# Row maxima of attention scores from 64-row matmuls, the two heads of a pair in turn

## The chip, the cores and the metric

The kernel runs on one core of one Trainium2 chip. The metric is the time on the device in microseconds (us), the median over the runs of a kernel. A core has five engines: TensorE (PE in the rows, its weight loads PEld), VectorE (DVE), ScalarE (ACT), GpSimd (POOL) and the sync engine (SP), which here only issues DMAs. They run side by side and wait for each other by counting semaphores.

## The reference

One transformer block on x of 8 batches, 512 tokens and 128 features: layer norm with shift and scale, attention with 16 heads of 64 features, a gated residual, then a mixture of 8 experts (top 2). The part around the change is the attention of one batch:

```python
q = (h @ Wq).reshape(b, s, 16, 64)
k = (h @ Wk).reshape(b, s, 16, 64)
v = (h @ Wv).reshape(b, s, 16, 64)
bias = transpose(rel_bias[buckets], (2, 0, 1))[None]
scores = einsum('bqhd,bkhd->bhqk', q, k) * 0.25 + bias
attn = softmax(scores, axis=-1)
out = einsum('bhqk,bkhd->bqhd', attn, v).reshape(b, s, 16 * 64) @ Wo
```

The softmax over the keys subtracts for each query a value near its row's maximum. That value only has to be near: what is subtracted cancels when the row is divided by its sum.

## The kernel before, in words

All of the attention comes first (tiles of the maxima start from 73.4 to 1042.5 us of the profiled span), the experts after it. The attention goes through the 8 batches, and in each through 8 pairs p of heads (h = 0 and 1). One pass of the loop, a slot, handles three pairs at once, in an order written out by hand for every engine in a function `slot` of its own:

- pair p itself: the row maxima are transposed (L885), the scores with keys on the partitions are made (L909 the high part, L921 the low parts with the bias far from the diagonal and the maxima), VectorE adds the bias near the diagonal (`near_bias`, L725) and ScalarE takes the exponential (`exponentials`, L595);
- pair p-1: the weighted values (L938, four steps kt) and the sums of the row (`denominators`, L952);
- pair p+1: its row maxima. TensorE makes eight tiles of scores with queries on the partitions (`maxima_scores`, L901), each 128 queries by 512 keys, into two PSUM banks MX[:, 0] and MX[:, 1] by turns, and VectorE adds the bias and takes the maximum of each row (`row_maxima`, L714: a search of 0.7 us and a short instruction that writes the result out and raises the semaphore mx_found);
- pair p+2: keys and queries are projected (L874 to L876), split into a high and a low half, and placed by SP with DMAs (`place_pair`).

The operands of the tiles lie on all 128 partitions. For head h, kab[..., h, 0, :] holds the high half of the keys on the 64 partitions `rows(h)` and the low half on the other 64, and qa[..., h, :] holds the high half of the queries twice. So a matmul over 128 partitions adds high times high and high times low.

A tile i of the maxima waits for what it needs: tile 0 for the semaphore a0_placed (the DMAs of head 0), the first tile of head 1 for a1_placed (those of head 1), and each tile from the third on for mx_found of the tile two before it, whose bank it writes again. TensorE takes its instructions in the order of the program, so an instruction that waits holds all that stand behind it. `place_pair` issues the copies in the order: keys high of head 0 and 1, keys low, then the queries' high half, twice for head 0 and twice for head 1 (L472, L473), so head 1 is last.

The values are multiplied in fp32 with 64 output columns for each head, both heads at once in the two column halves of the array (L938; L952 likewise). All other matmuls of a slot use the full array.

Of the kernel before, what the change touches and what calls it, by code (L numbers as in the profile page):

```python
# [21 lines left out]
P = 128  # L22
# [3 lines left out]
NT = S // P  # L26
# [105 lines left out]
def attention(nc, ps, x, wq, wk, wv, wo, rel_bias, cT, wmod, onehot, pick, ident, flip,  # L132
              x1_dram, line_dram, line_bf_dram, far_dram, g_attn, g_ffn, modT, stats2, eye):
    with ExitStack() as ctx:
        def sb(name, shape, dt=F32):
            return ctx.enter_context(nc.sbuf_tensor(name, shape, dt))
# [18 lines left out]
        kab = sb("kab", [P, 2, 2, 2, S], F32R)  # L155
        qa = sb("qa", [P, 2, 2, S], F32R)
# [63 lines left out]
        def stream_sem(name, per_batch):  # L220
            s = sem(name)
            counted.append((s, per_batch))
            return s
# [18 lines left out]
        mx_mm = stream_sem("mx_mm", 8 * NP)  # L242
# [23 lines left out]
        ST, MX = ps[:, 0:4, :], ps[:, 4:6, :]  # L266
# [4 lines left out]
        def rows(h):  # L271

            return slice(DK * h, DK * h + DK)
# [4 lines left out]
        def at(b, per_batch, c):  # L278

            return (b + 1) * per_batch + c  # L280
# [9 lines left out]
        with nc.Block() as block:  # L290
# [375 lines left out]
            def _(dve):  # L666
# [38 lines left out]
                def row_maxima(b, p, tiles):  # L705

                    for i in tiles:
                        h, t = i // NT, i % NT
                        if i == 0:
                            dve.wait_ge(max_t_mm, at(b, NP, p))  # L710
                        dve.wait_ge(mx_mm, at(b, 8 * NP, 8 * p + i + 1)).then_inc(maxima_begun, 1)
                        off = (NT - 1 - t) * P
                        at_h = DK * (1 - h) + t
                        nc.vector.tensor_tensor_reduce(  # L714
                            out=MX[:, i % 2, :], in0=MX[:, i % 2, :],
                            in1=bias_qk[:, (2 * p + h) % H, off:off + S], scale=1.0, scalar=-3.0e38,
                            op0=ALU.add, op1=ALU.max,
                            accum_out=row_max[:, t, at_h:at_h + 1]).then_inc(mx_found, 1)
# [116 lines left out]
            def _(pe):  # L835
                def transpose_tokens(b):

                    pe.wait_ge(xn_ready, at(b, 1, 1))
                    pe.wait_ge(q_lo_ready, at(b, NP, 0))
                    for t in range(NT):  # L840
                        ins = nc.tensor.transpose(MISC[:, t * P:(t + 1) * P], xn[:, t, :], eye[:, :])
                    ins.then_inc(xt_done, 1)
# [25 lines left out]
                def project_queries(b, p):  # L868
                    pe.wait_ge(k_lo_ready, at(b, NP, p + 1))
                    project(p, 1)  # L870
# [8 lines left out]
                def transpose_maxima(b, p):  # L879

                    pe.wait_ge(mx_found, at(b, 8 * NP, 8 * (p + 1)))
                    if p == 1:
                        pe.wait_ge(v_copied, at(b, 2 * NT, 2 * NT - 1))
                    for t in range(NT):
                        ins = nc.tensor.transpose(MX[0:MROWS, 0, t * P:(t + 1) * P], row_max[:, t, :], eye[:, :])  # L885
                    ins.then_inc(max_t_mm, 1)

                def maxima_scores(b, p, tiles):

                    for i in tiles:  # L890
                        h, t = i // NT, i % NT
                        if i == 0:
                            pe.wait_ge(a0_placed, at(b, 64 * NP, 64 * (p + 1)))
                            pe.wait_ge(m_placed, at(b, H, 2 * p))
                        if i == 1 and p == 2:
                            pe.wait_ge(v_copied, at(b, 2 * NT, 2 * NT))
                        if i == NT:
                            pe.wait_ge(a1_placed, at(b, 64 * NP, 64 * (p + 1)))
                        if i >= 2:
                            pe.wait_ge(mx_found, at(b, 8 * NP, 8 * p + i - 1))  # L900
                        nc.tensor.matmul(MX[:, i % 2, :], qa[:, p % 2, h, t * P:(t + 1) * P],  # L901
                                         kab[:, p % 2, h, 0, :], start=True, stop=True).then_inc(mx_mm, 1)

                def scores_a(b, p, u):

                    h, kt0 = u // 2, 2 * (u % 2)
                    pe.wait_ge(p_ready, at(b, 4 * NP, 4 * p + u - 1))
                    for kt in (kt0, kt0 + 1):
                        nc.tensor.matmul(ST[:, kt, :], kab[:, p % 2, h, 0, kt * P:(kt + 1) * P],  # L909
                                         qa[:, p % 2, h, :], start=True, stop=False)  # L910

                def scores_b(b, p, u):

                    h, kt0 = u // 2, 2 * (u % 2)
                    if u == 0:
                        pe.wait_ge(b_placed, at(b, 64 * NP, 64 * (p + 1)))
                        pe.wait_ge(m_placed, at(b, H, 2 * p + 1))
                    if u == 2:
                        pe.wait_ge(m_placed, at(b, H, 2 * p + 2))
                    for kt in (kt0, kt0 + 1):  # L920
                        ins = nc.tensor.matmul(ST[:, kt, :], kab[:, p % 2, h, 1, kt * P:(kt + 1) * P],  # L921
                                               qb[:, p % 2, h, :], start=False, stop=True)
                    ins.then_inc(st_mm, 1)
# [5 lines left out]
                def weighted_values(b, p, kt):  # L929

                    if kt == 0:
                        pe.wait_ge(p_ready, at(b, 4 * NP, 4 * (p + 1)))
                        pe.wait_ge(o_ready, at(b, NP, p))
                        if p == 0:
                            pe.wait_ge(v_copied, at(b, 2 * NT, 2 * NT))
                    for h in range(2):
                        n = (2 * p + h) % H
                        ins = nc.tensor.matmul(PV[rows(h), :], v_sb[:, kt, n * DK:(n + 1) * DK],  # L938
                                               probs[:, p % 2, h, kt, :], start=kt == 0, stop=kt == NT - 1)
                    if kt == NT - 1:  # L940
                        ins.then_inc(pv_mm, 1)
# [23 lines left out]
                def slot(b, p, outputs=True, ahead=True, project=True, prior=True, following=True):  # L965
                    transpose_maxima(b, p)
                    if p == 6 and project:
                        transpose_tokens(b + 1)
                    scores_a(b, p, 0)
                    scores_a(b, p, 1)  # L970
                    scores_b(b, p, 0)
                    scores_b(b, p, 1)
                    if outputs:
                        weighted_values(b, p - 1, 0)
                    if ahead:
                        maxima_scores(b, p + 1, (0, 1))
                    if p == 1 and prior:
                        pe.wait_ge(q_lo_ready, at(b, NP, 3))
                        output_projection(b - 1)
                    scores_a(b, p, 2)  # L980
                    scores_b(b, p, 2)
                    if ahead:
                        maxima_scores(b, p + 1, (2,))
                    if outputs:
                        denominators(b, p - 1, project)
                    if ahead:
                        maxima_scores(b, p + 1, (3,))
                    scores_a(b, p, 3)
                    scores_b(b, p, 3)
                    if project:  # L990
                        project_keys(b, p + 2)
                    if ahead:
                        maxima_scores(b, p + 1, (4, 5))
                    if outputs:
                        weighted_values(b, p - 1, 1)
                    if ahead:
                        maxima_scores(b, p + 1, (6,))
                    if outputs:
                        weighted_values(b, p - 1, 2)
                    if ahead:  # L1000
                        maxima_scores(b, p + 1, (7,))
                    if project:
                        project_queries(b, p + 2)
                    if outputs:
                        weighted_values(b, p - 1, 3)
                    if p == 0:
                        values(b)
# [9 lines left out]
                for n in range(2 * H):  # L1017
                    if n >= 2:
# [4 lines left out]
                                     start=True, stop=True).then_inc(qk_flip, 1)  # L1023
                pe.wait_ge(in_kq, 16)
                pe.wait_ge(gates_read, 1)
                for h in range(H):
                    if h >= 4:
                        pe.wait_ge(kq_done, h - 3)
                    nc.tensor.matmul(ps[:, h % 4, 0:BANDW], flip_sb, bias_kq[:, h, :],
                                     start=True, stop=True).then_inc(kq_flip, 1)  # L1030
# [17 lines left out]
                for p in range(NP):  # L1048
                    pe.wait_ge(o_ready, at(B - 1, NP, NP - 1 if p < NP - 1 else NP))
                    for t in range(NT):  # L1050
                        ins = nc.tensor.matmul(ST[:, t, 0:D], o_sb[:, p, t * P:(t + 1) * P], wo_sb[:, p, :],
                                               start=p == 0, stop=p == NP - 1)
# [547 lines left out]
```

## Time and profile before

| | us |
|---|---|
| median of three runs | 1365.51 (1365.2 to 1368.71) |
| the profiled execution, its own time | 1367.01 |
| its span | 1364.7 |
| TensorE busy | 1232.0 (90%) |
| VectorE busy | 963.4 (71%) |
| GpSimd busy | 709.4 (52%) |
| ScalarE busy | 658.9 (48%) |
| weight loads of TensorE | 730.8 (54%) |

The profile is one execution. Its page gives the busy time of each engine and a view of 40 slices; behind it stand views that can be asked for a stretch: groups of instructions by line, a timeline, waits, and the landing times of DMAs. In the timeline an instruction's length runs from its issue to the modelled arrival of its result, and instructions of one kind that follow each other are merged into a row with their count. Matmuls overlap in it, so the cost of one in a stream is the distance from its start to the next one's start, not its length.

### The profile page before, as it was taken

What the parts mean: (1) busy time and instruction counts of PE and PEld (TensorE: products, weight loads), DVE (VectorE), ACT (ScalarE), POOL (GpSimd) and SP (SyncE); (2) the same over time, 40 slices, a digit from 0 to 9 for tenths busy, and PEclk for the clock granted to TensorE, in tenths of its full rate; (3) what the DMA queues carried; (4) which work ended last, traced back from release to release, by engine and by line L of the source; (5) the groups of instructions that cost most, each with busy time, mean ns of one, the idle gap of its engine ahead of it and who ended that gap; (6) DMA issues with size and microseconds to landing.
All of it is one profiled execution on the core that took longest, in us unless ns stands there. A gap on an engine that the chain in (4) does not pass through costs nothing. (4 is left out here: it accounts for less than half of the span.)

```text
span 1364.7 us, 20262 instructions
## 1 busy us (share of the span) xinstructions
PE 1232.0 (90%) x5660; PEld 730.8 (54%) x5660; DVE 963.4 (71%) x2528; ACT 658.9 (48%) x1060; POOL 709.4 (52%) x470
## 2 busy tenths in 40 slices
PE   4789999999999999999999999999998665299991
PEld 1354446445544644464455446445643454299991
DVE  5568885887788588858867885887687455266665
ACT  3535554556455455545554554555455111144440
POOL 1026654665566465736555654666467077444441
PEclk9689999999999999999999999999999755599996
DMA  7644543555354355435544452645352431222226
GB/s 205 214 95 96 122 115 73 140 117 120 95 119 113 76 142 119 111 88 130 121 96 118 110 125 63 152 101 133 84 132 48 147 118 51 61 62 67 64 62 196
DMA packets 111956, 150.19 MB, mean 110 GB/s; under 512 B 16492, under 2 KB 56316, under 8 KB 111768
## 3 DMA queue, kind: packets, MB, share of 16 engines
q1 hardware_dynamic: 107528, 139.99, 41.5%
q0 software_dynamic: 4320, 8.92, 1.9%
q8 instruction: 49, 0.80, 0.2%
q14 instruction: 59, 0.48, 0.1%
HBM read 34.59 MB, written 14.56 MB: 36 GB/s over the span
## 5 line engine op out<-in xcount | busy, mean ns | idle before, releaser
L542 POOL TENSOR_TENSOR half_sum<-probs 128x1024 f32<-128x1024 f32 x128 | 304.1, 2376 | 329.7 <-ACT probs L595 329.7
L714 DVE CUSTOM_DVE_ANT_0 ps<-ps,bias_qk 128x512 f32<-128x512 f32 x512 | 349.8, 706 | 90.8 <-PE ps L901 90.4
L595 ACT ACTIVATE probs<-ps 128x1024 f32<-128x1024 f32 x256 | 255.6, 1021 | 75.4 <-DVE ps L725 75.3
L938 PE MATMUL ps<-probs,v_sb 128*64 128x512 f32 x1024 | 276.5, 620 | 3.9 <-DVE o_sb L741 3.9
L725 DVE TENSOR_TENSOR ps<-ps,bias_kq 128x218 f32<-128x218 f32 (+1 forms) x512 | 195.0, 436 | 86.9 <-PE ps L921 85.8
L901 PE MATMUL ps<-kab,qa 128*128 128x512 f32 x512 | 213.7, 456 | 2.3 <-DVE row_max L714 2.1
L547 POOL TENSOR_TENSOR key_sum<-half_sum 128x512 f32<-128x512 f32 x128 | 186.0, 1453 | 54.2 <-PE ps L952 44.7
L901 PEld LDWEIGHTS ps<-kab,qa 128*128 128x128 f32 x512 | 91.3, 188 | 226.7 <-DVE row_max L714 109.4
L909 PE MATMUL ps<-qa,kab 128*128 128x512 f32 x512 | 160.4, 415 | 1.8 <-ACT probs L595 1.6
L921 PE MATMUL ps<-qb,kab 128*128 128x512 f32 x512 | 154.7, 404 | 0.0
L531 POOL TENSOR_TENSOR residue<-sums,inv_sum 128x512 f32<-128x512 f32 x64 | 81.9, 1279 | 79.1 <-ACT inv_sum L612 79.1
L601 ACT ACTIVATE sums<-ps 128x512 f32<-128x512 f32 x64 | 38.3, 599 | 162.4 <-PE ps L952 162.4
L1239 POOL DMA_INDIRECT y_dram<-y_sb,rows x71 | 68.1, 959 | 93.2 <-ACT y_sb L1285 93.2
L921 PEld LDWEIGHTS ps<-qb,kab 128*128 128x128 f32 x512 | 92.4, 189 | 34.6 <-issue 17.1
L618 ACT ACTIVATE qb<-ps 4x512 fp32r<-4x512 f32 x128 | 75.2, 587 | 65.0 <-PE ps L885 63.3
L909 PEld LDWEIGHTS ps<-qa,kab 128*128 128x128 f32 x512 | 87.4, 191 | 26.8 <-ACT probs L595 17.5
L587 ACT ACTIVATE q_hi<-ps 128x512 fp32r<-128x512 f32 x64 | 38.2, 597 | 127.7 <-PE ps L876 127.7
L938 PEld LDWEIGHTS ps<-probs,v_sb 128*64 128x64 f32 x1024 | 51.6, 135 | 90.0 <-issue 90.0
L732 DVE SCALAR_TENSOR_TENSOR residue<-residue,inv_sum 128x512 f32<-128x512 f32 x64 | 81.5, 1273 | 11.5 <-POOL residue L531 11.5
L1229 POOL DMA_INDIRECT rows_dram<-ext,slot_at x64 | 65.7, 1027 | 37.2 <-DVE slot_at L1377 18.0
L714 DVE DVE_READ_ACCUMULATOR2_ANT row_max<- 128x1 f32 x512 | 72.6, 142 | 0.0
L1441 DVE COPY hidT<-ps 128x384 f32<-128x384 f32 x71 | 39.6, 558 | 42.2 <-PE ps L1549 35.1
(170 smaller groups left out, 1843.8 us busy)
## 6 DMA issues: line engine op xcount, KB each, us to landing
kab<-k_hi SPq DMA_DIRECT2D x128, 256.0 KB, 3.8
qa<-q_hi SPq DMA_DIRECT2D x256, 128.0 KB, 2.4
kab<-k_lo SPq DMA_DIRECT2D x128, 128.0 KB, 3.5
qb<-q_lo SPq DMA_DIRECT2D x128, 128.0 KB
rows<-rows_dram SPq DMA_DIRECT2D x71, 65.0 KB
y_in<-y_dram SPq DMA_DIRECT2D x8, 512.0 KB, 5.0
bias_qk<-line_bf_dram SPq DMA_DIRECT2D x1, 3584.0 KB, 14.5
w_raw<-w SPq DMA_DIRECT2D x8, 352.0 KB, 6.2
```

The lines of the kernel that those rows point to most:

```text
L531: nc.gpsimd.tensor_tensor(residue[:, :], sums[:, :], inv_sum[:, :], ALU.mult).then_inc(residue_ready, 1)
L542: nc.gpsimd.tensor_tensor(half_sum[:, :], pr[:, 0:2, :].rearrange("p t s -> p (t s)"), pr[:, 2:4, :].rearrange("p t s -> p (t s)"), ALU.ad ...
L547: nc.gpsimd.tensor_tensor(key_sum[:, h, :], half_sum[:, 0:S], half_sum[:, S:], ALU.add).then_inc(keys_summed, 1)
L595: nc.scalar.activation(probs[:, p % 2, h, kt:kt + 2, :], ST[:, kt:kt + 2, :], ACT.Exp).then_inc(p_ready, 1)
L618: nc.scalar.activation(qb[o:o + NT, p % 2, h, :], MX[o:o + NT, 0, :], ACT.Copy).then_inc(m_placed, 1)
L714: nc.vector.tensor_tensor_reduce(out=MX[:, i % 2, :], in0=MX[:, i % 2, :], in1=bias_qk[:, (2 * p + h) % H, off:off + S], scale=1.0, scalar ...
L725: ins = nc.vector.tensor_tensor(ST[:, kt, lo:hi], ST[:, kt, lo:hi], bias_kq[:, 2 * p + h, off:off + hi - lo], ALU.add)
L732: nc.vector.scalar_tensor_tensor(out=residue[:, :], in0=residue[:, :], scalar=2.0, in1=inv_sum[:, :], op0=ALU.add, op1=ALU.mult).then_inc( ...
L901: nc.tensor.matmul(MX[:, i % 2, :], qa[:, p % 2, h, t * P:(t + 1) * P], kab[:, p % 2, h, 0, :], start=True, stop=True).then_inc(mx_mm, 1)
L909: nc.tensor.matmul(ST[:, kt, :], kab[:, p % 2, h, 0, kt * P:(kt + 1) * P], qa[:, p % 2, h, :], start=True, stop=False)
L921: ins = nc.tensor.matmul(ST[:, kt, :], kab[:, p % 2, h, 1, kt * P:(kt + 1) * P], qb[:, p % 2, h, :], start=False, stop=True)
L938: ins = nc.tensor.matmul(PV[rows(h), :], v_sb[:, kt, n * DK:(n + 1) * DK], probs[:, p % 2, h, kt, :], start=kt == 0, stop=kt == NT - 1)
```

## The change

The eight tiles of the row maxima are numbered otherwise: tile i is now head i % 2 and query block i // 2, where it was head i // 4 and block i % 4. The matmul of a tile takes only the 64 partitions `rows(h)` of both operands, so it multiplies the high halves alone and uses the rows 0 to 63 of the array for head 0 and 64 to 127 for head 1; the low half of the keys is left out of the maxima. The wait for a1_placed moves from tile 4 to tile 1. In TensorE's slot, tile 3 moves from behind the row sums to directly behind tile 2.

```diff
--- before.py
+++ after.py
@@ -705,7 +705,7 @@
                 def row_maxima(b, p, tiles):
 
                     for i in tiles:
-                        h, t = i // NT, i % NT
+                        h, t = i % 2, i // 2
                         if i == 0:
                             dve.wait_ge(max_t_mm, at(b, NP, p))
                         dve.wait_ge(mx_mm, at(b, 8 * NP, 8 * p + i + 1)).then_inc(maxima_begun, 1)
@@ -888,18 +888,18 @@
                 def maxima_scores(b, p, tiles):
 
                     for i in tiles:
-                        h, t = i // NT, i % NT
+                        h, t = i % 2, i // 2
                         if i == 0:
                             pe.wait_ge(a0_placed, at(b, 64 * NP, 64 * (p + 1)))
                             pe.wait_ge(m_placed, at(b, H, 2 * p))
                         if i == 1 and p == 2:
                             pe.wait_ge(v_copied, at(b, 2 * NT, 2 * NT))
-                        if i == NT:
+                        if i == 1:
                             pe.wait_ge(a1_placed, at(b, 64 * NP, 64 * (p + 1)))
                         if i >= 2:
                             pe.wait_ge(mx_found, at(b, 8 * NP, 8 * p + i - 1))
-                        nc.tensor.matmul(MX[:, i % 2, :], qa[:, p % 2, h, t * P:(t + 1) * P],
-                                         kab[:, p % 2, h, 0, :], start=True, stop=True).then_inc(mx_mm, 1)
+                        nc.tensor.matmul(MX[:, h, :], qa[rows(h), p % 2, h, t * P:(t + 1) * P],
+                                         kab[rows(h), p % 2, h, 0, :], start=True, stop=True).then_inc(mx_mm, 1)
 
                 def scores_a(b, p, u):
 
@@ -980,11 +980,9 @@
                     scores_a(b, p, 2)
                     scores_b(b, p, 2)
                     if ahead:
-                        maxima_scores(b, p + 1, (2,))
+                        maxima_scores(b, p + 1, (2, 3))
                     if outputs:
                         denominators(b, p - 1, project)
-                    if ahead:
-                        maxima_scores(b, p + 1, (3,))
                     scores_a(b, p, 3)
                     scores_b(b, p, 3)
                     if project:
```

On TensorE, in a steady slot, this stands before, from the first two tiles of the maxima to the first score matmuls behind the row sums (L901 the maxima, L909 and L921 the scores, L952 the row sums):

```order
L901 MATMUL ps<-kab,qa 128x512 [waits m_placed,a0_placed]
L901 MATMUL ps<-kab,qa 128x512
L909 MATMUL ps<-qa,kab 128x512 [waits p_ready]
L909 MATMUL ps<-qa,kab 128x512
L921 MATMUL ps<-qb,kab 128x512 [waits m_placed]
L921 MATMUL ps<-qb,kab 128x512
L901 MATMUL ps<-kab,qa 128x512 [waits mx_found]
L952 MATMUL ps<-key_sum,minus_ones 64x512 [waits q_lo_ready,keys_summed]
L952 MATMUL ps<-key_sum,minus_ones 64x512
L901 MATMUL ps<-kab,qa 128x512 [waits mx_found]
L909 MATMUL ps<-qa,kab 128x512 [waits p_ready]
L909 MATMUL ps<-qa,kab 128x512
```

And this stands there now, over the same stretch:

```order
L901 MATMUL ps<-kab,qa 128x512 [waits m_placed,a0_placed]
L901 MATMUL ps<-kab,qa 128x512 [waits a1_placed]
L909 MATMUL ps<-qa,kab 128x512 [waits p_ready]
L909 MATMUL ps<-qa,kab 128x512
L921 MATMUL ps<-qb,kab 128x512 [waits m_placed]
L921 MATMUL ps<-qb,kab 128x512
L901 MATMUL ps<-kab,qa 128x512 [waits mx_found] x2
L952 MATMUL ps<-key_sum,minus_ones 64x512 [waits q_lo_ready,keys_summed]
L952 MATMUL ps<-key_sum,minus_ones 64x512
L909 MATMUL ps<-qa,kab 128x512 [waits p_ready]
```

The second L901 has gained a wait for a1_placed; the fourth has moved ahead of L952, and its wait for mx_found now stands ahead of the row sums and not behind them.

Further on in the same slot, from the key projection (L874 to L876) to the second step of the weighted values (L938), before:

```order
L874 MATMUL ps<-h_hi,wqk_h 128x512 [waits sums_copied,q_lo_ready]
L875 MATMUL ps<-h_lo,wqk_h 128x512
L876 MATMUL ps<-h_hi,wqk_l 128x512
L901 MATMUL ps<-kab,qa 128x512 [waits mx_found,a1_placed]
L901 MATMUL ps<-kab,qa 128x512 [waits mx_found]
L938 MATMUL ps<-probs,v_sb 64x512 x2
L901 MATMUL ps<-kab,qa 128x512 [waits mx_found]
L938 MATMUL ps<-probs,v_sb 64x512 x2
L901 MATMUL ps<-kab,qa 128x512 [waits mx_found]
```

and now:

```order
L874 MATMUL ps<-h_hi,wqk_h 128x512 [waits sums_copied,q_lo_ready]
L875 MATMUL ps<-h_lo,wqk_h 128x512
L876 MATMUL ps<-h_hi,wqk_l 128x512
L901 MATMUL ps<-kab,qa 128x512 [waits mx_found] x2
L938 MATMUL ps<-probs,v_sb 64x512 x2
L901 MATMUL ps<-kab,qa 128x512 [waits mx_found]
L938 MATMUL ps<-probs,v_sb 64x512 x2
L901 MATMUL ps<-kab,qa 128x512 [waits mx_found]
L874 MATMUL ps<-h_hi,wqk_h 128x512 [waits k_lo_ready]
```

The order is the same there. The first of the two L901 behind the projection no longer waits for a1_placed, and it and its neighbour are of different heads.

VectorE's order of instructions is the same; only the head and the query block of each tile differ.

## Rows read from the trace of the kernel before

**Rows 1.** Page, TensorE clock granted in 40 slices, tenths.

```profile
PEclk9689999999999999999999999999999755599996
```

**Rows 2.** Stretch: from:to, length, busy and count of each engine, clock, DMA.

```profile
260.00:410.00 150.00, 149.07 (x631) 76.80 (x630) 118.87 (x295) 82.53 (x119) 88.26 (x50) 1.00 0.48 113
```

**Rows 3.** Timeline of TensorE, one slot; start us, length us, instruction, count.

```profile
306.94 0.63 PE L885 MATMUL ps<-eye,row_max 128*68 128x128 f32 x4
...
310.49 0.74 PE L901 MATMUL ps<-kab,qa 128*128 128x512 f32 x2
311.07 0.68 PE L909 MATMUL ps<-qa,kab 128*128 128x512 f32 x2
...
312.05 0.47 PE L901 MATMUL ps<-kab,qa 128*128 128x512 f32 x1
312.46 1.08 PE L952 MATMUL ps<-key_sum,minus_ones 128*64 128x512 f32 x4
313.46 0.50 PE L901 MATMUL ps<-kab,qa 128*128 128x512 f32 x1
313.80 0.63 PE L909 MATMUL ps<-qa,kab 128*128 128x512 f32 x2
...
314.96 0.39 PE L875 MATMUL ps<-h_lo,wqk_h 128*128 128x512 f32 x1
315.18 0.39 PE L876 MATMUL ps<-h_hi,wqk_l 128*128 128x512 f32 x1
315.41 0.61 PE L901 MATMUL ps<-kab,qa 128*128 128x512 f32 x2
315.95 1.08 PE L938 MATMUL ps<-probs,v_sb 128*64 128x512 f32 x4
316.96 0.49 PE L901 MATMUL ps<-kab,qa 128*128 128x512 f32 x1
317.39 1.08 PE L938 MATMUL ps<-probs,v_sb 128*64 128x512 f32 x4
318.40 0.50 PE L901 MATMUL ps<-kab,qa 128*128 128x512 f32 x1
318.74 0.40 PE L874 MATMUL ps<-h_hi,wqk_h 128*128 128x512 f32 x1
...
320.54 0.63 PE L885 MATMUL ps<-eye,row_max 128*68 128x128 f32 x4
```

**Rows 4.** VectorE in that slot: the short instructions that end tiles 0, 1, 3, 4.

```profile
311.83 0.14 DVE L714 DVE_READ_ACCUMULATOR2_ANT row_max<- 128x1 f32 x1
...
312.48 0.14 DVE L714 DVE_READ_ACCUMULATOR2_ANT row_max<- 128x1 f32 x1
...
314.77 0.14 DVE L714 DVE_READ_ACCUMULATOR2_ANT row_max<- 128x1 f32 x1
...
316.61 0.14 DVE L714 DVE_READ_ACCUMULATOR2_ANT row_max<- 128x1 f32 x1
```

**Rows 5.** Weight loads in that slot; in brackets idle time before, and releaser.

```profile
311.02 0.30 PEld L909 LDWEIGHTS ps<-qa,kab 128*128 128x128 f32 x2 [0.23 <-ACT probs L595]
...
312.02 0.19 PEld L901 LDWEIGHTS ps<-kab,qa 128*128 128x128 f32 x1 [0.25 <-DVE row_max L714]
```

**Rows 6.** SP in that slot: the last copy of the queries for head 1.

```profile
308.44 0.60 SPq L473 DMA_DIRECT2D qa<-q_hi  x1
```

**Rows 7.** Line L473 alone: its time from issue to landing.

```profile
DMA to landing us min/median/max: 2.3/2.4/3.7
```

**Rows 8.** ScalarE in that slot: the copy of the row sums.

```profile
313.58 0.60 ACT L601 ACTIVATE sums<-ps 128x512 f32<-128x512 f32 x1 [1.70 <-PE ps L952]
```

**Rows 9.** VectorE in the slot before the sixth pair: end of tile 1.

```profile
283.94 0.14 DVE L714 DVE_READ_ACCUMULATOR2_ANT row_max<- 128x1 f32 x1
```

**Rows 10.** Weight loads of that same slot: the row sums.

```profile
284.20 0.20 PEld L952 LDWEIGHTS ps<-key_sum,minus_ones 128*64 128x64 f32 x4 [0.36 <-issue]
```

**Rows 11.** Weight loads in the slot with the output projection: tile 5.

```profile
232.59 0.19 PEld L901 LDWEIGHTS ps<-kab,qa 128*128 128x128 f32 x1 [0.38 <-DVE row_max L714]
```

## The prediction

> **What bounds the kernel now.** I read the page's clock row first, then the busy times of a steady stretch, then one slot on TensorE, and last what the engines around it do in that slot.
>
> TensorE runs at its full granted clock (level 2.4 GHz) through nearly all of the attention [rows 1]. In a steady stretch of 150 us it is busy for 149.07, VectorE for 118.87 and the others for less [rows 2]. So the attention lasts as long as TensorE's queue, and what the change is worth is read from the distance between starts there. A slot is 13.60 us (306.94 to 320.54) [rows 3]. The 64 pairs have 63 slots that make the next pair's maxima; the first pair's come before the loop.
>
> Four prices come out of those rows [rows 3].
> - A matmul of 512 columns in a stream of full-array ones costs 0.23 us (315.18 to 315.41).
> - The first one behind a block of 64-column matmuls costs 0.34 (318.40 to 318.74): 0.11 more, since its weights cannot be loaded during the matmul before it.
> - A lone one between two 64-column blocks costs 0.43 (316.96 to 317.39): another 0.09 before the next block starts. L901's two tiles ahead of L938 show the same 0.09: 315.41 to 315.95 is 0.54, or twice 0.23 and the rest.
> - A 64-column block costs 1.01 (315.95 to 316.96).
>
> So a change in how the array is divided costs 0.09 for emptying it and up to 0.11 for a weight load in the open. Before the change there are two divisions, full and 64 columns. The change adds a third: 64 rows.
>
> **The tiles' waits.** Tile 2 is already at its limit: VectorE ends tile 0 at 311.83 + 0.14 = 311.97 [rows 4], and tile 2's weights load at 312.02, released by just that [rows 5]; so a wake-up is 0.05. VectorE ends tile 1 at 312.48 + 0.14 = 312.62 [rows 4]. Today TensorE covers that time with the row sums (312.46 to 313.46) and makes tile 3 behind them [rows 3]. That is the important reading: tile 3 comes late on purpose.
>
> **The change part by part, steady slot.**
>
> A. Tiles 0 and 1. Tile 1 must now wait for head 1's operands. Their last copy is issued at 308.44 [rows 6] and lands 2.4 us later [rows 7], at 310.84; with the wake-up tile 1 loads at 310.89, while tile 0 loaded at 310.49 [rows 3]. So the two hardly overlap, and behind tile 1 stand L909 and L921, for which VectorE and ScalarE wait. Tile 1 costs 0.43, and L909 loads at 311.32 where it did at 311.02 (there held by ScalarE's exponential, so a faster pair would have given nothing) [rows 5]. Everything to tile 2 is 0.30 later, and tile 2 pays 0.09 more for the new division: it could load near 312.45. This is hidden by B, so it costs 0 by itself. VectorE's tile 1 starts when its tile 0 is through, which a tile 1 ready by about 311.4 does not delay.
>
> B. Tiles 2 and 3. Tile 3 must wait for 312.62 + 0.05 = 312.67, and the row sums stand behind it. They load at 312.67 + 0.43 = 313.10 and not at 312.46: +0.64. Behind them a tile of 0.34 is gone (313.46 to 313.80), but L909 is now the first behind the block and pays the 0.11: -0.23. Together +0.41. Also behind the row sums is their copy by ScalarE (313.58, 0.60 long) [rows 8], for which the key projection waits; it becomes 0.64 later while the projection becomes 0.41 later, and by these rows still ends some 0.05 ahead of it. I cost it at 0; if it is late, it is by a tenth or so.
>
> C. Tiles 4 and 5 now run at once, if the two halves overlap. Before: L876 to L938 is 315.95 - 315.18 = 0.77 [rows 3]. Now: 0.23 + 0.09 to empty, 0.11 load, 0.23 for both, 0.09: 0.75. So -0.02: the overlap is paid back in the two changes of division.
>
> D. Tile 6 waits for VectorE's tile 4. A tile that loads in the open at 313.46 has its maximum at 314.77 + 0.14 = 314.91, 1.45 later [rows 3, 4], 1.50 with the wake-up; tile 6 could load 0.43 + 1.01 = 1.44 behind tile 4. +0.06. (A tile in a stream: 315.41 to 316.61 + 0.14 = 316.75, 1.34, as today.)
>
> E. Tile 7 stands between L938 and the query projection. Before 0.34; now 0.43 and 0.11 for L874's load: +0.20. Tile 6 between two L938 costs 0.43 either way: 0.
>
> Sum 0.41 - 0.02 + 0.06 + 0.20 = +0.65 in the 47 steady slots: 30.6 us.
>
> Two kinds of slot differ, 8 slots each. Before the sixth pair's scores (pair 6's maxima) TensorE is behind VectorE: tile 1 ends at 283.94 + 0.14 [rows 9], tile 3 loads at 284.13, the row sums at 284.56 where they did at 284.20 [rows 10]: +0.36 - 0.23 = 0.13, and with C, D, E 0.37: 3.0 us. In the slot with the output projection (pair 2's maxima), tiles 0 and 1 stand ahead of that projection with all operands there: 0.43 + 0.11 for 0.34 + 0.23, -0.03. Then VectorE is late with its residual work and tile 5 waits for tile 3's maximum today (232.59) [rows 11] and would still, which takes up B and C: only E is left, 0.17: 1.4 us.
>
> VectorE and ScalarE get no less and no more work. Total 30.6 + 3.0 + 1.4 = 35 us, on the profiled execution's own 1367.0: 1402.0. That execution is 1.5 over the median of the runs, 1365.5, so I predict 1400.5, rounded 1400.
>
> **The unknown.** The trace has no 64-row matmul. What going to and from 64 rows costs lies between 0 (if 64 rows count as the full array) and the 0.09 and 0.11 of the 64-column change. I take the latter, the nearest row: it too is a division of the same array into halves. The Trainium skill, page TensorEngine Tiling (Array Packing), section Key Properties, states the same as a rule for all divisions: changing the tiling mode drains the engine, changing the tile within a mode does not. By that rule the sum stands as above; the 64-column rows agree, and no row here has the 64-row case.
>
> **Rivals.**
>
> 1. No price for going to 64 rows, overlap works. B stays at 0.41, as it comes from VectorE. C is 0.54 for 0.77, -0.23; D +0.06 (1.34 + 0.05 against 0.23 + 0.09 + 1.01); E 0. Steady +0.24: 11.3 us; pair 6: 0.36 - 0.23 - 0.17 = -0.04, -0.3; pair 2: -0.23, -1.8. Total +9: 1375. For it: nothing here excludes it. Against it: the 64-column rows.
>
> 2. Division costs as I say, but the halves do not overlap (the change does not do what it says). C +0.23 more, D's 0.06 gone: +0.17 in 55 slots, 9 us: 1410. Against it: the two heads' L938 in the column halves are a block of 1.01 for four passes, so halves do run at once.
>
> 3. The packing pays in full (the other side): tiles 1 and 5 cost nothing (0.23 each), tile 3 neither (0.34), 0.80 a slot, 63 slots: -50, 1315. It decides only if tile 3 finds tile 1 done when tile 2 is, that is if VectorE's second search ended 0.65 us sooner, if head 1's copies landed 0.35 sooner, and if the division were free. The rows speak against all three. The Trainium skill, page TensorE: Matmul & The Clock Gate, section Measured speedup vs the span model, has tiles in different row groups take one matmul's time and about 4 ns for each further tile. By that rule the pair in C is one matmul long, as in my sum, and rival 3 is what it would give if no wait stood in between.
>
> 4. Losses and gains cancel, within 0.3% (about what a measurement of this kernel can tell from no change): B would have to be half its size on top of rival 1, for instance by a first maximum that is ready sooner since 64 rows are passed faster.
>
> **How the numbers follow.** Forecast 0.62, rival 1 0.17, rival 2 0.10, rival 3 0.05, rival 4 0.04, a little for others (0.02, faster). Faster 0.07, same 0.04, slower 0.89. The range takes in rivals 1 and 2: 1373 to 1412.
>
> **What would show it.** In a steady slot of the changed kernel: slot length 14.25; tile 3 released by VectorE's L714, 0.65 behind tile 2, and the row sums 0.43 behind it; tile 1 released by the DMA of the queries, 0.40 behind tile 0; tiles 4 and 5 starting within hundredths of each other; 0.32 from L876's start to tile 4 and tile 7 to L874 0.43, where it is 0.34. A slot near 13.8 would be rival 1. It is wrong in its core if tile 3 does not wait, or if the slot is shorter than 13.6.

## The result, and the profile after

| | before | after |
|---|---|---|
| median, us | 1365.36 (1363.87 to 1368.71, 4 runs) | 1403.93 (1402.91 to 1406.04, 4 runs) |
| ratio to before, 95% interval | | 1.0281 (1.0258 to 1.0304) |

The changed kernel is 38.6 us slower. I had forecast 1400 and a range of 1373 to 1412.

The page of the profile after, in its lines on TensorE's busy time and its clock:

```profile
PE 1269.9 (91%) x5660; PEld 718.6 (51%) x5660; DVE 962.3 (69%) x2528; ACT 653.2 (47%) x1060; POOL 706.5 (50%) x470
...
PEclk9689999999999999999999999999999855599996
```

The clock row is that of before [rows 1] but for one slice, and TensorE is 38 us busier with the same 5660 matmuls. That is what a reader meets first, and it says little: waits of some tenths lie under the modelled lengths of the matmuls ahead of them and so count as busy.

The first and last start of the transposes L885, which open each slot, of before:

```profile
L885 PEld LDWEIGHTS ps<-eye,row_max x256: 109/113/183, 82.0 to 1044.2; 128*68 128x68 f32 x128
```

and of after:

```profile
L885 PEld LDWEIGHTS ps<-eye,row_max x256: 110/113/183, 83.0 to 1082.5; 128*68 128x68 f32 x128
```

Between them lie 962.2 us before and 999.5 after. So of the 37.9 us by which the two profiled spans differ (1364.7 and 1402.6), 37.3 are in the attention's loop. The loop begins 1.0 later, but that is within the scatter: in the traces of the experiments whose edit leaves all that is ahead of the loop alone, it begins between 80.9 and 82.7 us.

One steady slot of after, TensorE's timeline (start us, length us, instruction, count), the answer to [rows 3]:

```profile
318.35 0.63 PE L885 MATMUL ps<-eye,row_max 128*68 128x128 f32 x4
...
321.91 0.83 PE L901 MATMUL ps<-kab,qa 64*128 64x512 f32 x2
...
323.79 0.80 PE L901 MATMUL ps<-kab,qa 64*128 64x512 f32 x2
324.52 1.08 PE L952 MATMUL ps<-key_sum,minus_ones 128*64 128x512 f32 x4
325.53 0.72 PE L909 MATMUL ps<-qa,kab 128*128 128x512 f32 x2
...
327.01 0.39 PE L876 MATMUL ps<-h_hi,wqk_l 128*128 128x512 f32 x1
327.33 0.51 PE L901 MATMUL ps<-kab,qa 64*128 64x512 f32 x2
327.76 1.08 PE L938 MATMUL ps<-probs,v_sb 128*64 128x512 f32 x4
328.83 0.50 PE L901 MATMUL ps<-kab,qa 64*128 64x512 f32 x1
...
330.27 0.50 PE L901 MATMUL ps<-kab,qa 64*128 64x512 f32 x1
330.70 0.50 PE L874 MATMUL ps<-h_hi,wqk_h 128*128 128x512 f32 x1
...
332.60 0.63 PE L885 MATMUL ps<-eye,row_max 128*68 128x128 f32 x4
```

The slot is 332.60 - 318.35 = 14.25 us, where it was 13.60. The weight loads in it, with what released them:

```profile
322.25 0.18 PEld L901 LDWEIGHTS ps<-kab,qa 64*128 64x128 f32 x1
322.67 0.30 PEld L909 LDWEIGHTS ps<-qa,kab 128*128 128x128 f32 x2 [0.24 <-ACT probs L595]
...
323.79 0.48 PEld L901 LDWEIGHTS ps<-kab,qa 64*128 64x128 f32 x2 [0.37 <-DVE row_max L714]
...
328.82 0.18 PEld L901 LDWEIGHTS ps<-kab,qa 64*128 64x128 f32 x1 [0.87 <-DVE row_max L714]
```

the ends of VectorE's first two tiles:

```profile
323.25 0.14 DVE L714 DVE_READ_ACCUMULATOR2_ANT row_max<- 128x1 f32 x1
...
323.89 0.14 DVE L714 DVE_READ_ACCUMULATOR2_ANT row_max<- 128x1 f32 x1
```

and SP's last copy of the queries for head 1:

```profile
319.85 0.60 SPq L473 DMA_DIRECT2D qa<-q_hi  x1
```

Read from tile 0's start at 321.91. Tile 1 loads at 322.25, 0.34 behind it, and so does not overlap it; the copy it needs was issued at 319.85 and landed 2.35 us later, at 322.20. Tile 2 loads at 323.79, 1.88 behind tile 0: its row names VectorE, but that was through with tile 0 at 323.25 + 0.14 = 323.39, and the queue ahead of it with the array's new division reaches just there (two L921 from their start at 323.23, 0.46, and 0.09 more: 323.78). Tile 1's maximum is through at 323.89 + 0.14 = 324.03; tile 3 (merged with tile 2 in the rows) loads at 324.09, 0.30 behind tile 2; and the row sums start at 324.52, 2.61 behind tile 0; before that was 312.46 - 310.49 = 1.97. L909 behind the row sums starts at 325.53 and pays its load in the open. From L876 to L938 is 327.76 - 327.01 = 0.75, and tiles 4 and 5 are one merged row of 0.51 us: they lie on top of each other. Tile 6 is released by VectorE, at 328.82, 1.49 behind tile 4. Tile 7 to L874 is 330.70 - 330.27 = 0.43, where it was 0.34.

### The profile page after: what moved, and what is told of

It is laid out like the page before. It is cut to its first block and busy times, and to the rows that moved or that the text cites. A ratio compares the mean times of both kernels' runs of the same rounds, so it can differ in the third digit from the quotient of the medians.

```text
span 1402.6 us, 20206 instructions
## 1 busy us (share of the span) xinstructions
PE 1269.9 (91%) x5660; PEld 718.6 (51%) x5660; DVE 962.3 (69%) x2528; ACT 653.2 (47%) x1060; POOL 706.5 (50%) x470
## 5 line engine op out<-in xcount | busy, mean ns | idle before, releaser
L714 DVE CUSTOM_DVE_ANT_0 ps<-ps,bias_qk 128x512 f32<-128x512 f32 x512 | 346.9, 709 | 83.2 <-PE ps L901 82.6
L938 PE MATMUL ps<-probs,v_sb 128*64 128x512 f32 x1024 | 277.7, 623 | 3.9 <-DVE o_sb L741 3.9
L901 PE MATMUL ps<-kab,qa 64*128 64x512 f32 x512 | 195.2, 499 | 5.3 <-DVE row_max L714 2.7
L901 PEld LDWEIGHTS ps<-kab,qa 64*128 64x128 f32 x512 | 78.7, 184 | 224.0 <-DVE row_max L714 125.3
L909 PE MATMUL ps<-qa,kab 128*128 128x512 f32 x512 | 169.4, 432 | 1.1 <-ACT probs L595 0.8
L921 PE MATMUL ps<-qb,kab 128*128 128x512 f32 x512 | 154.9, 404 | 0.0
L909 PEld LDWEIGHTS ps<-qa,kab 128*128 128x128 f32 x512 | 82.0, 190 | 73.3 <-issue 53.8
L921 PEld LDWEIGHTS ps<-qb,kab 128*128 128x128 f32 x512 | 92.3, 189 | 35.3 <-issue 17.4
L938 PEld LDWEIGHTS ps<-probs,v_sb 128*64 128x64 f32 x1024 | 51.9, 136 | 85.9 <-issue 85.9
L732 DVE SCALAR_TENSOR_TENSOR residue<-residue,inv_sum 128x512 f32<-128x512 f32 x64 | 86.0, 1344 | 12.8 <-POOL residue L531 12.8
L714 DVE DVE_READ_ACCUMULATOR2_ANT row_max<- 128x1 f32 x512 | 72.4, 141 | 0.0
L952 PE MATMUL ps<-key_sum,minus_ones 128*64 128x512 f32 x256 | 69.0, 617 | 0.0
```

What stands on the lines that cost most here:

```text
L714: nc.vector.tensor_tensor_reduce(out=MX[:, i % 2, :], in0=MX[:, i % 2, :], in1=bias_qk[:, (2 * p + h) % H, off:off + S], scale=1.0, scalar ...
L732: nc.vector.scalar_tensor_tensor(out=residue[:, :], in0=residue[:, :], scalar=2.0, in1=inv_sum[:, :], op0=ALU.add, op1=ALU.mult).then_inc( ...
L901: nc.tensor.matmul(MX[:, h, :], qa[rows(h), p % 2, h, t * P:(t + 1) * P], kab[rows(h), p % 2, h, 0, :], start=True, stop=True).then_inc(mx ...
```

## The experiments

Each was compared with the kernel before, run beside it. The first four ran together (before 1364.48), the next three together (before 1366.89), the last alone (before 1367.31).

### The order alone, with full rows, and tile 3 alone

The changed kernel's order and waits, each tile again over all 128 rows:

```diff
-    nc.tensor.matmul(MX[:, h, :], qa[rows(h), p % 2, h, t * P:(t + 1) * P],
-                     kab[rows(h), p % 2, h, 0, :], ...)
+    nc.tensor.matmul(MX[:, i % 2, :], qa[:, p % 2, h, t * P:(t + 1) * P],
+                     kab[:, p % 2, h, 0, :], ...)
```

> The changed order of heads and tile 3 ahead of the row sums, but each tile again over all 128 rows. My theory (the cost has two parts: tile 3's wait for VectorE, which holds the row sums, and the price of going to and from 64 rows): only the wait is left, +0.41 us in 47 steady slots and +0.13 in 8, about 20 us over the kernel before, 1385 to 1386; steady slot 14.01. Rival, the division of the array is all of it and the order costs nothing: 1365. Rival, the order is all of it: 1404, as the changed kernel.

Measured: 1388.14, ratio 1.016 (1.0134 to 1.0186): 23.7 us over the kernel before, where I had 20.

The kernel before with tile 3 alone moved:

```diff
-    maxima_scores(b, p + 1, (2,))
+    maxima_scores(b, p + 1, (2, 3))
 denominators(b, p - 1, project)
-if ahead:
-    maxima_scores(b, p + 1, (3,))
 scores_a(b, p, 3)
```

> The kernel before with one edit: tile 3 directly behind tile 2, ahead of the row sums; numbering, full rows and the a1_placed wait at tile 4 as before. My theory: tile 3's wait for VectorE's tile 1 alone costs +0.41 in a steady slot (slot 14.01), 0.13 for pair 6 and more in the first slot of a batch pair as the run with full rows in the new order showed: 1385 to 1387, and equal to that run but for what a late landing of head 1's copies costs there. Rival, the early wait for head 1's copies is a good part of that run's cost: then this one is under 1380.

Measured: 1386.69, ratio 1.015 (1.0132 to 1.0167). The ratios of the two are the same within their intervals, and so are their loops in the trace (983.05 and 983.48 us between first and last slot). So of the order it is tile 3's place that costs, and the early wait for head 1 adds nothing that shows. The weight loads of a slot in the second of them, from tile 0 to the L909 behind the row sums:

```profile
328.17 0.30 PEld L901 LDWEIGHTS ps<-kab,qa 128*128 128x128 f32 x2 [0.81 <-issue]
...
329.70 0.19 PEld L901 LDWEIGHTS ps<-kab,qa 128*128 128x128 f32 x1 [0.23 <-DVE row_max L714]
330.35 0.19 PEld L901 LDWEIGHTS ps<-kab,qa 128*128 128x128 f32 x1 [0.46 <-DVE row_max L714]
330.78 0.20 PEld L952 LDWEIGHTS ps<-key_sum,minus_ones 128*64 128x64 f32 x4 [0.24 <-issue]
331.79 0.30 PEld L909 LDWEIGHTS ps<-qa,kab 128*128 128x128 f32 x2 [0.81 <-issue]
```

Tiles 2 and 3 are both released by VectorE's L714, 0.65 apart, and the row sums follow 0.43 behind tile 3: 330.78 - 328.17 = 2.61 from tile 0. That is the same 2.61 as in the changed kernel, where tile 0 and 1 hardly overlap and tile 2 has a change of division ahead of it. Both are hidden behind the one wait, that of tile 3.

### 64 rows alone, in the old order

```diff
-    nc.tensor.matmul(MX[:, i % 2, :], qa[:, p % 2, h, t * P:(t + 1) * P],
-                     kab[:, p % 2, h, 0, :], ...)
+    nc.tensor.matmul(MX[:, i % 2, :], qa[rows(h), p % 2, h, t * P:(t + 1) * P],
+                     kab[rows(h), p % 2, h, 0, :], ...)
```

> The order and numbering of the kernel before, but each tile over the 64 rows of its head. No two neighbours of a cluster are in different halves except none, so nothing overlaps. My theory: each cluster beside full-array matmuls pays 0.09 to empty the array and 0.11 for the load, both ways where both neighbours are full-array: tiles 0 and 1 +0.24 up to the row sums (0.09, 0.11 and what the later scores add), tile 3 +0.20, tiles 4 and 5 +0.21, tile 7 +0.20, tile 6 nothing: 0.85 in a steady slot, 0.81 in the slot of pair 6, 0.40 in that of pair 2, in all +50 us, 1415. Rival, going to 64 rows is free: 1365.

Measured: 1416.26, ratio 1.0376 (1.0353 to 1.04). TensorE's timeline of a slot: tile 3 and the L909 behind it, then the end of the key projection, tiles 4 and 5, and L938:

```profile
325.14 0.50 PE L901 MATMUL ps<-kab,qa 64*128 64x512 f32 x1
325.56 0.74 PE L909 MATMUL ps<-qa,kab 128*128 128x512 f32 x2
...
327.07 0.39 PE L876 MATMUL ps<-h_hi,wqk_l 128*128 128x512 f32 x1
327.39 0.73 PE L901 MATMUL ps<-kab,qa 64*128 64x512 f32 x2
328.05 1.08 PE L938 MATMUL ps<-probs,v_sb 128*64 128x512 f32 x4
```

This is the case that the trace of before did not have. Tile 3 to L909 is 0.42 (325.14 to 325.56) and L909 itself starts in the open, where a full tile took 0.34 there. Tiles 4 and 5, here in the same half, take 0.66 to L938 (327.39 to 328.05); in the changed kernel, in two halves, they take 0.43 (327.33 to 327.76). So the overlap of two halves is worth 0.23, one whole matmul, and a change to 64 rows costs what one to 64 columns does. The total, 51.8 us over the kernel before where I had 50, is closer than its parts: by the starts of L885 the steady slots are 0.87 longer for 0.85, but those of pair 2 are 0.78 longer where I had 0.40, and those of pairs 6 and 7 0.53 and 0.49 where I had 0.81 and 0.85. These misses cancel. The Trainium skill, page TensorEngine Tiling (Array Packing), section Key Properties, has it that changing the tiling mode drains the engine. The 0.42 around tile 3 agrees with that, but whether it is emptying that fills the 0.09 these rows cannot show. The Trainium skill, page TensorE: Matmul & The Clock Gate, section Measured speedup vs the span model, has each further tile of a packed group cost about 4 ns. The changed kernel agrees as far as hundredths of a us show: its tiles 4 and 5 end 0.51 us after the start of the first, where one alone takes 0.50.

### Tiles 4 and 5 alone as a pair of halves

All tiles full but these two, TensorE's order as before:

```diff
-    h, t = i // NT, i % NT
+    h, t = ((0, 0), (0, 1), (0, 2), (1, 0), (0, 3), (1, 1), (1, 2), (1, 3))[i]
...
-    if i == NT:
+    if i == 3:
         pe.wait_ge(a1_placed, at(b, 64 * NP, 64 * (p + 1)))
...
+    part = rows(h) if i in (4, 5) else slice(0, P)
```

> The kernel before with only tiles 4 and 5 as 64-row matmuls of the two heads, all other tiles full, and TensorE's order as before. (For this tiles 3 and 4 change heads, so the wait for head 1's copies stands at tile 3, which comes 3 us after they have landed.) My theory: an overlapping pair between full-array neighbours costs 0.75 from the key projection to the weighted values where two full tiles cost 0.77, and tile 6 then waits 0.06: +0.04 in 55 slots, +2 us, no change that can be measured. Rival, overlap pays and the change of division is free here: -0.17, -9 us, 1356 to 1358. Rival, no overlap: +0.2, +10 us, 1376.

Measured: 1368.44, ratio 1.0012 (1.0002 to 1.0023). Its key projection, pair and L938 (in this kernel L902 and L939):

```profile
329.97 0.39 PE L876 MATMUL ps<-h_hi,wqk_l 128*128 128x512 f32 x1
330.29 0.50 PE L902 MATMUL ps<-kab,qa 64*128 64x512 f32 x2
330.72 0.65 PE L939 MATMUL ps<-probs,v_sb 128*64 128x512 f32 x2
```

330.72 - 329.97 = 0.75, as in the changed kernel, against 0.77 with two full tiles. So overlap that works brought 0.02 at its own place, and tile 6's wait for VectorE takes more than that back (a steady slot is 13.64 for 13.60). Its 0.23 goes into the one change of division that is new, from the full array to 64 rows ahead of tile 4 (0.09 and 0.11); the change ahead of L938 was there before. By the same prices a pair with full-array matmuls on both sides would pay twice and lose some 0.17 (an estimate; no run has it).

### Tile 3 put back

```diff
-    maxima_scores(b, p + 1, (2, 3))
+    maxima_scores(b, p + 1, (2,))
 denominators(b, p - 1, project)
+if ahead:
+    maxima_scores(b, p + 1, (3,))
 scores_a(b, p, 3)
```

> The changed kernel with tile 3 put back behind the row sums. The naive reading (B is +0.41 and undoing it gives it back): 1404 - 20 = 1384. My theory: with B's wait gone, what it hid comes out (tile 1's wait for the queries of head 1 and the change of division at tile 2, together +0.41 up to the row sums), and tile 3 alone pays +0.20 for its own change of division: 0.85 in a steady slot, 0.56 for pair 7, 0.64 for pair 6, 0.17 for pair 2: +44 us over the kernel before, 1409, so slower than the changed kernel by some 5.

Measured: 1416.92, ratio 1.0381 (1.035 to 1.0412). The sign was as my theory had it and against the naive reading: taking the dearest term away made the kernel slower still, by 13 us of which one slot of the trace, shown below, may hold half. The weight loads of tile 0 and tile 2 in a slot, and TensorE's row sums behind them:

```profile
334.44 0.18 PEld L901 LDWEIGHTS ps<-kab,qa 64*128 64x128 f32 x1 [0.81 <-issue]
...
336.35 0.18 PEld L901 LDWEIGHTS ps<-kab,qa 64*128 64x128 f32 x1 [0.36 <-issue]
336.77 1.08 PE L952 MATMUL ps<-key_sum,minus_ones 128*64 128x512 f32 x4
```

Tile 2 loads 336.35 - 334.44 = 1.91 behind tile 0, where it was 1.53 before [rows 3, 5], and its releaser is no longer VectorE. What tile 3's wait had hidden is now the slot's own: the row sums start 336.77 - 334.44 = 2.33 behind tile 0, which gives back only 0.28 of the 2.61, and tile 3 costs 0.43 in its old place. A steady slot is 0.16 longer than in the changed kernel (14.42 for 14.26, by the starts of L885). But I was 8 us low, and the trace has one place where most of that lies in this execution, TensorE's timeline behind a tile 0:

```profile
591.97 0.49 PE L901 MATMUL ps<-kab,qa 64*128 64x512 f32 x1
594.49 0.79 PE L901 MATMUL ps<-kab,qa 64*128 64x512 f32 x1 [2.04 <-DMA qa<-q_hi]
595.21 1.22 PE L909 MATMUL ps<-qa,kab 128*128 128x512 f32 x2
596.23 1.05 PE L921 MATMUL ps<-qb,kab 128*128 128x512 f32 x2
```

and the stretch around it (from:to, length, busy and count of each engine, clock, DMA share, GB/s):

```profile
593.00:605.00 12.00, 10.51 (x22) 4.96 (x24) 4.43 (x13) 3.44 (x7) 3.62 (x2) 0.57 0.08 18
```

Tile 1 waited 2.04 us for the copies of head 1's queries. After that idle time the matmuls are twice as far apart (595.21 to 596.23 for two, 1.02, where two behind a load in the open took 0.56 in the changed kernel), and the granted clock of the stretch is 0.57: most of it was spent at 1.2 GHz and not at 2.4. The starts of L885 put this slot at 26.8 us where its like in the other batches take 20.2, so it holds 6.6 of my 8. Whether the executions that were only timed had such a place is not known, and so far the rest stays open.

### The early wait for head 1 alone

```diff
-    if i == NT:
+    if i == 1:
         pe.wait_ge(a1_placed, at(b, 64 * NP, 64 * (p + 1)))
```

> The kernel before with one edit: the wait for a1_placed at tile 1 and not at tile 4; all else as before. My theory: tile 1 then loads 0.02 to 0.05 later than it would and its load lies in the open, +0.07 in 5 of 8 slots, 2.5 us, and one or two slots in an execution have copies that land 1 to 1.5 us late (3.7 in place of 2.4 from issue to landing), which today nobody waits for: +1 to +3. In all +3 to +6, 1368 to 1371. Rival: nothing, 1365. Rival: it is the main cost of the change, 1385 or more.

Measured: 1367.74 in 12 runs, ratio 1.0008 (0.9994 to 1.0021): 0.9 us, and at most 2.9. My 3 to 6 was too much; by itself the wait costs next to nothing with full rows. In its trace the tiles of the maxima were held by the queries' copies in

```profile
  DMA qa<-q_hi: 19.3, 47
```

(us in total, times; 8.1 in 10 before). The waiting is there, but it hardly lengthens a slot, since L909 behind it is held by ScalarE anyway [rows 5]. By the starts of L885 two slots of this execution are 1.3 longer each, from copies that landed late, and of the others' medians none moves by more than 0.05.

### Fewer changes of division

If each change costs up to 0.2, it should also pay to take one away that was always there. The kernel before, with steps 1 and 2 of the weighted values together and tiles 6 and 7 behind them:

```diff
 weighted_values(b, p - 1, 1)
-if ahead:
-    maxima_scores(b, p + 1, (6,))
-if outputs:
-    weighted_values(b, p - 1, 2)
-if ahead:
-    maxima_scores(b, p + 1, (7,))
+    weighted_values(b, p - 1, 2)
+if ahead:
+    maxima_scores(b, p + 1, (6, 7))
```

> The kernel before with steps 1 and 2 of the weighted values next to each other and tiles 6 and 7 (full rows) together behind them: two changes of division fewer in a slot. My theory, that each change of division costs 0.09 and up to 0.11 also where the trace shows it only between full array and 64 columns: 2.78 us from the first of these blocks to the query projection become 2.52, -0.26 in 63 slots, -16 us, 1349. Rival: VectorE gets tiles 6 and 7 later and the transposes of the maxima wait for tile 7, which takes it back: 1365 or more.

Measured: 1350.58, ratio 0.9887 (0.9866 to 0.9909): 13.9 us faster than the kernel before, and some 53 faster than the changed one. TensorE's timeline of a slot: its start, the blocks, tiles 6 and 7, the query projection, and the next slot's start:

```profile
304.30 0.63 PE L885 MATMUL ps<-eye,row_max 128*68 128x128 f32 x4
...
313.33 1.94 PE L938 MATMUL ps<-probs,v_sb 128*64 128x512 f32 x8
315.20 0.74 PE L901 MATMUL ps<-kab,qa 128*128 128x512 f32 x2
315.78 0.40 PE L874 MATMUL ps<-h_hi,wqk_h 128*128 128x512 f32 x1
...
317.58 0.63 PE L885 MATMUL ps<-eye,row_max 128*68 128x128 f32 x4
```

From the first block to L874 is 315.78 - 313.33 = 2.45, where it was 318.74 - 315.95 = 2.79 [rows 3]: 0.34 less, and 0.08 better than I had, since the first of two neighbouring blocks takes only 0.86 (1.87 for both, less 1.01). A steady slot is 317.58 - 304.30 = 13.28 long for 13.60. By the starts of L885 in the trace two slots in eight, those that make the maxima of pairs 6 and 7, gained nothing (13.90 for 13.93 and 14.65 for 14.62), so six in eight with 0.33 make the 14 to 16 us. What bounds those two slots is not TensorE's queue alone.

The same edit on the changed kernel, where tiles 6 and 7 also become a pair of halves:

> The changed kernel with steps 1 and 2 of the weighted values next to each other and tiles 6 and 7 behind them as an overlapping pair of the two halves. My theory, from the changed kernel's rows: from the first of the two blocks to the query projection it is 2.94 us (0.06 of it tile 6's wait); it becomes 0.95 + 1.01 + 0.43 = 2.39, so -0.55 in a steady slot and about -0.5 in the others: -34 us against the changed kernel, 1370, and still over the kernel before, since tile 3's wait stays. Rival, VectorE's searches hold it (tiles 6 and 7 wait for the maxima of 4 and 5, or the transposes for tile 7): 1385 or more.

Measured: 1377.1, ratio 1.0078 (1.0058 to 1.0099): 27 us faster than the changed kernel, not 34. The local sum held:

```profile
320.27 1.94 PE L938 MATMUL ps<-probs,v_sb 128*64 128x512 f32 x8
322.14 0.50 PE L901 MATMUL ps<-kab,qa 64*128 64x512 f32 x2
322.56 0.50 PE L874 MATMUL ps<-h_hi,wqk_h 128*128 128x512 f32 x1
```

From the block to L874 is 322.56 - 320.27 = 2.29 where I had 2.39. What is missing is first of all in the slots that differ: by the starts of L885 those with the maxima of pair 7 took 15.16 us in both kernels, where I had 0.55 less, and those of pairs 6 and 1 gained 0.30 and 0.35. With the medians of all slots the loop would be 28 us shorter. It is 25.0 shorter in the trace, and those last 3 us lie mostly in single slots with late copies. The maxima were held by them in

```profile
  DMA qa<-q_hi: 78.1, 136
```

against, in the changed kernel,

```profile
  DMA qa<-q_hi: 16.4, 45
```

and the copy that comes last took (issue to landing)

```profile
DMA to landing us min/median/max: 2.4/2.9/3.8
```

where its median was 2.4 before [rows 7]. The shorter slot issues the last of the queries' copies 2.94 us behind the last of the keys' copies, where it was 3.59. That these slow each other is my reading of it and was not tried by itself. In one slot tile 0 waited 1.20 us and tile 1 0.93 for the copies; then the granted clock was 0.57 over 4 us (786 to 790), and the slot took 16.07 us for 13.97.

## Why the prediction was right, and where it was not

- **TensorE bounds the attention.** Right for most slots: 37.3 us came in its loop, at an unchanged clock. But I took this to hold in the slots with pair 7's maxima too, and shortening TensorE's queue there gained nothing, as the runs with tiles 6 and 7 together show.
- **A, tiles 0 and 1 do not overlap.** Right: 0.34 apart for the 0.40 forecast (I had put the copies' landing some hundredths late). That this costs nothing beside B is shown by the run with full rows and the run with tile 3 alone, both 2.61 from tile 0 to the row sums and equal in time.
- **B, +0.41.** Right: the row sums 0.64 later, 0.23 back behind them; alone it measured about 20 us (1386.69 on 1366.89). One sign that I named was wrong: tile 3 came 0.30 behind tile 2 and not 0.65. My own parts A and B gave 312.67 - 312.45 = 0.22; the 0.65 holds where the tiles keep the full rows, as in the run with tile 3 alone.
- **C, -0.02; D, +0.06; E, +0.20.** Right in the steady slot: 0.75, tile 6 released by VectorE at 1.49, tile 7 0.43. Only my words for C, that the overlap is paid back in two changes of division, count one that was there before. Together these should be the difference between the changed kernel and the one with its order and full rows. Each over its own kernel before, it is 38.6 - 23.7 = 14.9; my 0.24 in 55 slots and 0.17 in 8 are 14.6. So close a match has luck in it: in the slots of pair 7 the three terms cost nothing (15.16 in both kernels), which is 2 us less, and the first slot and the late copies below made up for it.
- **The price of going to 64 rows,** for which I had only the 64-column rows, is the same: a lone tile costs 0.42 to 0.43 to its end, and the pair in one half 0.66.
- **The slot:** 14.25 forecast, 14.25 in the slot shown.
- **The sum, 35 us:** 3.6 too low, a tenth; 2.3 too low for the loop of the profiled execution. By the starts of L885 the slots grew, in the median, by:

| maxima of pair | forecast | measured |
|---|---|---|
| 3, 4, 5 and 0 | 0.65 | 0.66 |
| 1 | 0.65 | 0.62 |
| 7 | 0.65 | 0.53 |
| 6 | 0.37 | 0.34 |
| 2 | 0.17 | 0.17 |

So taking pairs 1 and 7 as steady slots made the sum 1 us too high. Against that, the first slot grew by 1.47 (20.12 for 18.65; it varies from 18.0 to 20.1 over the runs), and the second by 0.64 and not 0.17, since no batch comes before it and it has no output projection, which I overlooked. And a step was left out: I used the median landing, 2.4, though its row gave a maximum of 3.7 [rows 7]. Before, in the slot of the sixth pair of the second batch, the last copy landed 3.7 us after its issue and nobody waited:

```profile
DMA to landing us min/median/max: 3.7/3.7/3.7
```

After, the copy of the same place took as long, 3.7, and now tile 1 stood in the queue for it:

```profile
291.40 0.18 PEld L901 LDWEIGHTS ps<-kab,qa 64*128 64x128 f32 x1 [0.81 <-issue]
293.09 0.18 PEld L901 LDWEIGHTS ps<-kab,qa 64*128 64x128 f32 x1 [1.51 <-DMA qa<-q_hi]
```

Tile 1 loads 1.69 behind tile 0 and not 0.34. There is one more such slot in the trace; each of the two is a little over 1 us longer than its neighbours. With these the loop's 37.3 us are accounted for to within 0.2.

Rival 3, packing that pays in full, and rival 4 fall by the changed kernel's own rows: tile 3 loaded at 324.09, when VectorE was through with tile 1 (324.03). Rivals 1 (no price for 64 rows) and 2 (no overlap) both fall by the run with 64 rows alone, set beside the changed kernel: the first would have left it at 1365, the second would have made tiles 4 and 5 take 0.66 in both.

## What to carry to other kernels

Packing two small matmuls into the halves of the array saved one matmul's time here, 0.23 us, and each change of the array's division cost 0.09 and up to 0.11: the single pair tried alone gained nothing, and grouping the blocks of an odd shape brought more here than packing did. A matmul that stands apart from its neighbour in a hand-written order may stand there to cover a wait: look at what releases it before moving it. And a wait moved ahead of the time when its data surely are there should be priced by the slowest landing, not the median, since the rare late copy then holds all that is queued.

## What the runs showed that I had not expected

One late copy can cost far more than its lateness: 2.04 us of waiting in the run with tile 3 put back was followed by matmuls at half the clock (0.57 granted over the 12 us around it), and waits of 1.20 and 0.93 us close together, in the changed kernel with tiles 6 and 7 as a pair, by 4 us at 0.57. It does not always follow: in the changed kernel tile 1's weights stood idle 1.51 us at 293.09, and the clock stayed full. And an undoing of the costliest term made things worse, as delays lay on top of each other and only the longest counted.
